# A sequence layer's input products in plain fp32 instead of split halves

**Profiler page.** One profiled execution on the slowest core, in us unless ns is written; L12 is line 12 of the kernel. 1 busy time (PEld: TensorE's weight loads), 2 busy tenths in 40 slices (PEclk: granted clock), 3 DMA queues, 4 the chain that ended last, 5 costly groups with the idle time before them and its releaser, 6 DMA issues.

```text
span 201.9 us, 4309 instructions
## 1 busy us (share of the span) xinstructions
PE 148.3 (73%) x896; PEld 131.9 (65%) x897; DVE 139.9 (69%) x622; ACT 120.6 (60%) x367; POOL 128.8 (64%) x178
## 2 busy tenths in 40 slices
PE   3789999999898989222203999999999999972000
PEld 3689999989897979212203888886877878840000
DVE  3945489999997977858550148887886888887100
ACT  2006697889796969824420356886786787763300
POOL 4404005376888887888873004889888988898840
PEclk9958999999999999955555899999999999997555
DMA  5899999979998545522292532544443454312200
GB/s 205 199 142 366 302 292 352 222 261 212 304 234 288 142 94 141 117 98 81 91 266 89 152 82 66 161 109 150 133 140 125 114 161 139 124 56 73 78 11 0
DMA packets 20793, 32.15 MB, mean 159 GB/s; under 512 B 3103, under 2 KB 15649, under 8 KB 20772
## 3 DMA queue, kind: packets, MB, share of 16 engines
q1 hardware_dynamic: 14416, 17.78, 28.4%
q0 software_dynamic: 4560, 12.62, 23.1%
q10 hardware_dynamic: 1796, 1.52, 4.7%
HBM read 18.11 MB, written 10.53 MB: 142 GB/s over the span
## 4 chain that ended last, share of the span: by engine, by line
PE 36%; POOL 27%; issue 18%; DVE 9%; DMA 4%; POOLq 1%; SPq 1%; ACT 0%; DVEq 0%
PE ps L943 14%; POOL sorted_rows L427 14%; PE ps L826 8%; PE ps L936 7%; PE ps L925 4%; POOL rstd L403 3%; POOL frs L443 3%; POOL out L446 2%; DMA gates<-in_gate_pack 2%; POOL xbo L409 2%; PE ps L931 2%; DVE wz_lo L494 1%; POOL lg L376 1%; DMA sorted_rows<-rows,dest 1%; DVE x2p L770 1%
## 5 line engine op out<-in xcount | busy, mean ns | idle before, releaser
L446 POOL DMA_INDIRECT out<-fout,token x39 | 40.3, 1034 | 7.6 <-issue 5.5
L427 POOL DMA_INDIRECT sorted_rows<-rows,dest x32 | 34.3, 1073 | 11.0 <-issue 11.0
L943 PE MATMUL ps<-w_gu,fxt 128*128 x156 | 40.1, 380 | 0.0
L443 POOL TENSOR_TENSOR frs<-fve,minus_half 128x1 f32<-128x1 f32 x39 | 22.3, 573 | 16.7 <-DVE fve L793 15.6
L943 PEld LDWEIGHTS ps<-w_gu,fxt 128*128 128x128 f32 x156 | 29.4, 190 | 4.0
L333 ACT ACTIVATE fout<-x2p,fnm,frs 128x256 f32<-128x256 f32 x39 | 23.3, 597 | 9.2 <-DVE fnm L779 8.9
L787 DVE SCALAR_TENSOR_TENSOR hid<-ps,fr,silu_g 128x128 f32<-128x128 f32 x39 | 13.7, 351 | 20.9 <-ACT silu_g L327 16.3
L936 PE MATMUL ps<-w_dn,hidt 128*128 x78 | 24.8, 400 | 2.0 <-ACT hidt L323 1.0
L327 ACT ACTIVATE silu_g<-ps,fr 128x128 f32<-128x128 f32 x39 | 14.3, 368 | 16.0 <-PE ps L943 15.9
L318 ACT ACTIVATE fxt<-ps 128x256 f32<-128x256 f32 x39 | 14.4, 369 | 8.8 <-PE ps L925 8.8
L261 ACT ACTIVATE zs<-ps 128x608 f32<-128x608 f32 x16 | 10.6, 665 | 12.8 <-PE ps L831 12.8
(11 more groups left out here) (143 smaller groups left out, 387.5 us busy)
## 6 DMA issues: line engine op xcount, KB each, us to landing
fr<-sorted_rows SPq DMA_DIRECT2D x39, 129.0 KB, 2.1
xts<-in_xt SPq DMA_DIRECT2D x8, 512.0 KB, 6.5
xbo<-in_x SPq DMA_DIRECT2D x8, 512.0 KB, 8.6
xbo<-bo_rows POOLq DMA_DIRECT2D x8, 512.0 KB, 5.8
w_gu<-in_wgu SPq DMA_DIRECT2D x8, 256.0 KB, 5.6
w_dn<-in_wdn SPq DMA_DIRECT2D x8, 128.0 KB, 5.7
sorted_rows<-empty_row ACTq DMA_DIRECT2D x5, 129.0 KB, 4.6
out<-fout,token POOLq DMA_INDIRECT x39, 2.5
```

What stands on the lines that cost most here:

```text
L427: pool.indirect_dma_start(sorted_rows[:, :], bass.IndirectOffsetOnAxis(dest[:, p2.slot, b:b + 1], axis=0), rows[:, p2.slot, b, :], None).t ...
L443: pool.tensor_tensor(frs[:, r:r + 1], fve[:, r:r + 1], minus_half[:, 0:1], ALU.pow).then_inc(frs_ready, 1)
L446: pool.indirect_dma_start(out[:, :], bass.IndirectOffsetOnAxis(token[:, old.slot:old.slot + 1], axis=0), fout[:, old.slot, :], None, bound ...
L943: mm = pe.matmul(ps[:, h, 0:2 * F], fxt[:, cur.c % R3, kc, :], w_gu[:, bass.ds(e_cur, 1), kc, :].rearrange("p a n -> p (a n)"), start=(kc ...
```

**Starting point.**

- median of three runs: 203.79 us (203.31 to 203.81)
- the profiled execution: 203.64 us, span 201.9 us
- TensorE matmul busy: 148.3 us (73%)
- VectorE busy: 139.9 us (69%)
- ScalarE busy: 120.6 us (60%)
- GpSimd busy: 128.8 us (64%)
- chain that ended last: TensorE 36%, GpSimd 27%, issue 18%, VectorE 9%

**Reference program.**

```python
delta = softplus(x @ Wd + bd);  dbar = mean(delta, -1)
Bt = x @ Wb + bb;  Ct = x @ Wc + bc          # 16 columns each
h = scan over the tokens: h = h * (1 - dbar) + dbar * Bt * sigmoid(mean(A))
y = (sum(h * Ct, -1) * x) @ Wo + bo
x = layernorm(x + y)
# then a mixture of 8 experts, each token to its best one, and again
x = layernorm(x + rw * expert(x))
```

**Patch.** The high and low halves of x and of the weights are no longer made; the operands of the products are x and the weights as loaded, in plain fp32, one matmul for each half of the features instead of three. The buffers of the halves are gone, and the ring of transposed input chunks has four slots instead of two, so that four chunks are loaded without a wait, and a later one waits for the products of the chunk four before it.

```diff
-        xbo, xts = sb("xbo", [P, RX, NB, D]), sb("xts", [P, R1, KC, NB * P])
-        xh, xl = sb("xh", [P, R1, KC, NB * P], fp32r), sb("xl", [P, R1, KC, NB * P], fp32r)
+        xbo, xts = sb("xbo", [P, RX, NB, D]), sb("xts", [P, RX, KC, NB * P])
...
             def load_xt(k):
-                wait(sp, xh_ready, k.n - 1)
-                wait(sp, xl_ready, k.n - 1)
-                sp.dma_start(xts[:, k.slot, :, :], xt[bass.ds(k.n, 1), :, :, :].rearrange("c p k t -> p (c k) t"))\
-                  .then_inc(xt_loaded[k.slot], 16)
+                wait(sp, wo_ready, (k.n - RX + 1) * NB)
+                sp.dma_start(xts[:, k.n % RX, :, :], xt[k.n, :, :, :])\
+                  .then_inc(xt_loaded[k.n % RX], 16)
...
-            split_hi(Step(0, 0, R1))
-            dve.wait_ge(wz_loaded, 16)
-            split_weights(wz_hi[:, :, 0:G0], wz_lo[:, :, 0:G0], wz[:, :, 0:G0])
             dve.wait_ge(bias_loaded, 16)
             split_bias(0, G0)
...
-            dve.wait_ge(wo_loaded, 16)
-            split_weights(wo_hi[:, :, :], wo_lo[:, :, :], wo_f[:, :, :])
...
-                if split_here(ff):
-                    split_hi(ff)
                 if p2.within(0, CH):
                     places(p2)
-                if split_here(ff) and not on_idle_pool(ff):
-                    split_lo(ff)
...
-            def products(dst, k, b, w_hi, w_lo, bias):
+            def products(dst, k, b, w, bias):
 
                 tok = slice(b * P, (b + 1) * P)
-                terms = [(xh, w_hi), (xh, w_lo), (xl, w_hi)]
-                for i, (xs, w) in enumerate(terms):
-                    for kc in range(KC):
-                        mm = pe.matmul(dst, xs[:, k.slot, kc, tok], w[:, kc, :], start=(i == 0 and kc == 0),
-                                       stop=(not bias and i == len(terms) - 1 and kc == KC - 1))
+                for kc in range(KC):
+                    mm = pe.matmul(dst, xts[:, k.n % RX, kc, tok], w[:, kc, :], start=(kc == 0), stop=(not bias and kc == KC - 1))
                 if bias:
```

More of the change, by code:

```diff
@@ L79, in ssm_attention_then_top1_moe @@
         wz = sb("wz", [P, KC, ZS])
-        wz_hi, wz_lo = sb("wz_hi", [P, KC, ZS], fp32r), sb("wz_lo", [P, KC, ZS], fp32r)
         wo_f = sb("wo_f", [P, KC, D])
-        wo_hi, wo_lo = sb("wo_hi", [P, KC, D], fp32r), sb("wo_lo", [P, KC, D], fp32r)
         gates = sb("gates", [P, KC, D + E + 1])
@@ L151, in ssm_attention_then_top1_moe @@
         x_loaded, bo_added = [sem(f"x_loaded{i}") for i in range(RX)], [sem(f"bo_added{i}") for i in range(RX)]
-        xt_loaded = [sem(f"xt_loaded{i}") for i in range(R1)]
+        xt_loaded = [sem(f"xt_loaded{i}") for i in range(RX)]
         consts_ready, empty_ready, empty_stored = sem("consts_ready"), sem("empty_ready"), sem("empty_stored")
         setup_mm, setup_dve, setup_act = sem("setup_mm"), sem("setup_dve"), sem("setup_act")
-        xh_ready, xl_ready = sem("xh_ready"), sem("xl_ready")
         z_ready, wo_ready, z_copied = sem("z_ready"), sem("wo_ready"), sem("z_copied")
@@ L185, in pad_regions @@
                 engine.dma_start(sorted_rows[bass.ds(end, P), :], empty_row[:, :]).then_inc(pads_stored, 16)
-        def on_idle_pool(k):
-            return isinstance(k.n, int) and k.n == 0
         block = ctx.enter_context(nc.Block())
@@ L379, in logits_of_products @@
                     pool.tensor_tensor(lg2[:, k.slot, :, :], lg1[:, k.slot, :, :], zs[:, k.slot, :, G0:G0 + E], ALU.add).then_inc(lg2_ready, 1)
[L381 to L386, removed]
             def step(k):
@@ L410, in add_bo @@
                         .then_inc(bo_added[f.n % RX], 16)
-                if on_idle_pool(ff):
-                    split_lo(ff)
                 if f.within(0, CH):
@@ L475, in _ @@
             link(dve.tensor_copy(below_r[:, :], below[:, :]))
[L476 to L494, removed]
             dve.wait_ge(gate_loaded, 16)
@@ L514, in _ @@
             dve.tensor_copy(wz[:, :, G0:G0 + E], gwt_f).then_inc(setup_dve, 1)
-            link(dve.tensor_copy(wz[:, :, G0 + E:ZS], ps[:, 0:KC, 0:E]))
-            dve.wait_ge(setup_dve, 8)
-            split_weights(wz_hi[:, :, G0:ZS], wz_lo[:, :, G0:ZS], wz[:, :, G0:ZS])
+            dve.tensor_copy(wz[:, :, G0 + E:ZS], ps[:, 0:KC, 0:E]).then_inc(setup_dve, 1)
             dve.wait_ge(setup_mm, 2)
@@ L522, in _ @@
             link(dve.tensor_copy(bias_f[0:2, G0:G0 + E], ps[0:2, 3, 0:E]))
-            dve.wait_ge(setup_dve, 11)
+            dve.wait_ge(setup_dve, 10)
             split_bias(G0, ZS)
-            dve.wait_ge(wo_loaded, 16)
-            split_weights(wo_hi[:, :, :], wo_lo[:, :, :], wo_f[:, :, :])
             def abs_z(k, p):
@@ L667, in integer_destinations @@
                 dve.tensor_copy(dest[:, k.slot, :], dest_f[:, k.slot, :]).then_inc(dest_ready, 1)
-            def split_here(k):
-                return k.within(1, CH)
             def step(k):
@@ L817, in _ @@
             mm.then_inc(setup_mm, 1)
-            pe.wait_ge(setup_dve, 9)
-            def products(dst, k, b, w_hi, w_lo, bias):
+            pe.wait_ge(setup_dve, 8)
+            pe.wait_ge(wz_loaded, 16)
+            def products(dst, k, b, w, bias):
                 tok = slice(b * P, (b + 1) * P)
-                terms = [(xh, w_hi), (xh, w_lo), (xl, w_hi)]
-                for i, (xs, w) in enumerate(terms):
-                    for kc in range(KC):
-                        mm = pe.matmul(dst, xs[:, k.slot, kc, tok], w[:, kc, :], start=(i == 0 and kc == 0),
-                                       stop=(not bias and i == len(terms) - 1 and kc == KC - 1))
+                for kc in range(KC):
+                    mm = pe.matmul(dst, xts[:, k.n % RX, kc, tok], w[:, kc, :], start=(kc == 0), stop=(not bias and kc == KC - 1))
                 if bias:
-                    if isinstance(k.n, int) and k.n == 0 and b == 0:
-                        pe.wait_ge(setup_dve, 12)
+                    if k.n == 0 and b == 0:
+                        pe.wait_ge(setup_dve, 11)
                     mm = pe.matmul(dst, two_ones[:, :], bias_hl[:, :], start=False, stop=True)
@@ L835, in tile_pair @@
                 if p == 0:
-                    pe.wait_ge(xh_ready, k.n + 1)
-                    pe.wait_ge(xl_ready, k.n + 1)
+                    pe.wait_ge(xt_loaded[k.n % RX], 16 * (k.n // RX + 1))
                 for b in (2 * p, 2 * p + 1):
                     wait(pe, z_copied, k.n * 2 + p)
-                    products(ps[:, b % 2, 0:ZS], k, b, wz_hi, wz_lo, True).then_inc(z_ready, 1)
+                    products(ps[:, b % 2, 0:ZS], k, b, wz, True).then_inc(z_ready, 1)
                 if isinstance(k.n, int) and k.n == 0 and p == 0:
-                    pe.wait_ge(setup_dve, 13)
+                    pe.wait_ge(wo_loaded, 16)
                 wait(pe, x1p_ready, (k.n - 2) * NB + 2 * p + 2)
                 for b in (2 * p, 2 * p + 1):
-                    products(ps[:, 2 + 2 * k.slot + p, b % 2 * D:(b % 2 + 1) * D], k, b, wo_hi, wo_lo, False).then_inc(wo_ready, 1)
+                    products(ps[:, 2 + 2 * k.slot + p, b % 2 * D:(b % 2 + 1) * D], k, b, wo_f, False).then_inc(wo_ready, 1)
             def ranks(k):
```

**Estimate beforehand.** TensorE was taken to bound the first phase until about 46 us, then GpSimd's unchanged 60 us or so from the first scatter. Terms +3.9 - 3.4 - 2.3, about -1.8 us, gave 202.0 us, 8 in 10 between 198.5 and 205.5.

**Outcome.** New time over old: 1.006, so slower.

The changed kernel is slower by 0.6%: ratio 1.006, 95% interval 1.0032 to 1.0088, with 204.1 to 205.2 us in the executions compared, against 203.62 us for the kernel before (median of 11, 202.97 to 204.63). Six of its eleven executions took 208.0 to 208.6 us, as five of ten did in the experiment with two slots (208.0 to 208.9); the ratio leaves them out, as none of the kernel before was that slow, and no trace of one was kept, so what made them longer is not shown. The profiled execution took 204.98 us.

What follows compares the result with a forecast made beforehand.

Steps and rivals of the forecast that it cites:

- The price of a product: First phase, TensorE: plain fp32 takes a 256-column output tile from 0.71 to 0.86 us, 1.3 us more per four-tile chunk.
- The first step that failed: First scatter on GpSimd: it waits for about three chunks of TensorE's dearer products, so +3.9 us.
- The second: Start of the first phase: without VectorE's splits the first product comes at about 7.5 us, 3.4 us earlier.
- The 2 to 3 us to be had from the clock: TensorE between 10 and 20 us: starting right after its warm-up, it should lose 2 to 3 us less.
- The sum for the first scatter: Start of the first scatter: +3.9 for products, -3.4 for the start, -2.3 for the clock, about -1.8 us.
- The third: Middle chunks: GpSimd's 60 us follow the first scatter; 1.2 us idle in TensorE's 9.67 us step just covers 1.3 us.
- The way to the other side that was named, 206 us: Clock drops at the start anyway and TensorE's step paces the middle chunks: about 206 us; slower by over 0.3% given 0.29.
- VectorE would answer sooner: Middle of the first phase: VectorE, rid of 1.2 and 0.7 us of splits per later chunk, answers TensorE sooner.

**Why the prediction was wrong.**

The main cause: plain fp32 costs TensorE 1.34 us more per chunk than three fp32r products, and with the change TensorE sets the pace of the whole first phase. From its first instruction at 3.45 us to its product of the scan of chunk 6 at 82.77 us it waits for no other engine. With the plain products alone, all splits kept, the kernel took 208.65 us, 5.05 us more than before. Leaving the splits out as well, which is the whole change, gave back 3.7 us, to about 204.9 us, all of it at the start: between the two traces the first product came 1.86 us earlier, and the first two tiles took 2.27 us less because TensorE ran them at full speed. The difference is the 0.6% that the change loses. The other way round, with rounded products as before (high halves only, no low halves made) the changed kernel took 198.5 to 201.2 us.

Point by point:

- The price of a product was right. It was read from the second phase, where two plain fp32 products of 256 columns took 0.86 us; in the first phase they took 0.865 us, against 0.71 us for the six fp32r products. The Trainium skill, "FP8 and Floating Point Precision", section "TensorE Precision Notes", says that true fp32 makes four passes through the array. By that the two products are an estimated 8 x 256 columns, 0.853 us at 2.4 GHz, and the trace agrees with its 0.865 us.
- The first step that failed: the first scatter was said to wait for about three chunks of products, 3.9 us. It waits for four, 5.4 us by the same price. GpSimd's program has the logits of chunk 2 ahead of the scatter of chunk 0, they wait for the scan of chunk 2, and TensorE takes that product only after the last products of chunk 3. In the changed kernel GpSimd stood 2.54 us at that place; with the logits put behind the scatter, the first scatter came 3.66 us earlier (0.35 us of that by an earlier start). With splits kept and plain products the first scatter moved by 4.49 us; of the missing 0.9 us, some 0.4 had been waits of TensorE in the kernel before, some 0.3 lie in its slower first two tiles, and the rest is not accounted for.
- The second: the first product was put at 7.5 us, 3.4 us earlier, by looking at VectorE's queue alone. It came at 9.18 us, 1.76 us earlier. TensorE's own warm-up matmuls (3.45 to 7.02 us) and gate products fill the time up to it without a gap. The trace of before already held this: there TensorE's gate products ended at 8.66 us, later than 7.5, and only the 2.28 us from there to 10.94 were a wait for VectorE.
- The 2 to 3 us to be had from the clock, by starting right after the warm-up, came in in the profiled execution: the first two tiles took 4.29 us from start to end (9.18 to 13.47 us) against 6.19 (10.94 to 17.13 us), in spite of products dearer by 0.67 us, so about 2.6 us. In the trace of before, the granted clock fell to 0.50 at 10 us after TensorE's idle 2.28 us; the changed kernel has no such idle time. But a start without a gap does not secure it: with 8 more matmuls put in front of the split products, and TensorE never idle, the profiled execution had half speed until nearly 15 us, and the time stayed at 203.8 us. How often the change brings these 2.6 us in other executions stays open.
- The sum for the first scatter was thus -1.8 us (+3.9 for the products, -3.4 for the start, -2.3 for the clock); measured, +0.36 us. The two steps that failed account for it: 1.5 us more products, and 1.6 us less from the start; the clock and the waits that went gave some 0.9 us of that back.
- The third: that after the first scatter GpSimd sets the pace in any case, with TensorE's 1.2 us of idle time per step just covering the 1.3 us. The step of 9.67 us that this was read from was the longest of the seven (7.66 to 9.67 us), and the trace has 1.05 us of idle time in it; after the change the steps of the middle are 9.47 us with none. That the first scatter's start does not set the end was also seen directly: with the logits put behind the scatter it came 3.66 us earlier, and the kernel took 2 to 3 us more, as its steps grew to 10.66 us. From the scan of chunk 2 to that of chunk 7 the kernel before took 44.19 us, the changed one 45.08, so that this step cost another 0.9 us. The way to the other side that was named, 206 us, had two conditions: TensorE's longer step sets the pace of the middle, which came, and the clock drops at the start all the same, which in the profiled execution (204.98 us) it did not.
- That VectorE would answer sooner was right and worthless: after the change VectorE is idle for 2.5 us in 8 us of the middle and waits for TensorE. The average step is 9.07 us with plain products and all splits kept, and 9.07 us without the splits.
- The ring of four input slots has no part in it: with two slots the changed kernel's ratio is 1.0048, with four 1.006.

**What to carry to other kernels.**

Work taken from one engine and paid on another is worth what the slower of the two queues says afterwards: add the price to the other engine's step and see whether its idle time still covers it in every step, not in the longest one. Where a term rests on "the first X waits for n chunks", count n in the program order of the engine that does X and of the engine it waits for. A start brought forward by one queue is bounded by the next one: list all that must be done before it, on every engine.

**What the runs showed of the hardware.**

The time at which TensorE reaches full speed at the start differs from one execution to the next. The 8 small gate products behind the same eight warm-up matmuls took 0.96 to 1.41 us in four traces, and 1.71 or 1.72 us in three others. With 0.96 us (the changed kernel with two input slots) the tiles of x ran at full speed from the first one, at 8.4 us; where 1.71 or 1.72 us was seen they did so only from about 15 to 16 us. The granted clock of those stretches reads 1.00 in both cases, so the speed has to be read from the durations: with four warm-up matmuls, four records of a 304-column tile took 2.37 us at 8.73 us and 1.29 us at 16.02 us in one and the same execution, which fits the levels of 1.2 and 2.4 GHz. A fall after full speed is another thing, and the granted clock does show it: in the kernel before, the gate products took 0.96 us, TensorE then stood idle for 2.28 us, and from 10 to 16 us the clock reads 0.50. The Trainium skill, "TensorE: Matmul & The Clock Gate", Part 1, tells that the array starts at half rate and that the cold stretch varies from run to run. The runs here agree, but the page puts the spread of the moment at about half a microsecond, and here some 7 us lie between early and late.
